# A recurrence's gate and input sums as three fp32r products, spread over sixteen slots

### What is the reference?

```python
def step(carry, xs):
    r, state = carry
    qt, kt, vt = xs
    r = decay * r + kt * vt
    retained = (qt * r).reshape(B, D)
    inp = retained @ Wi.T + bi
    gate = sigmoid(inp @ Wg.T + bg)
    blended = gate * state + (1.0 - gate) * inp
    state = tanh(blended @ A.T + inp @ Bm.T)
    out = state @ Wo.T + bo
    return (r, state), out
```

### What does the change do?

The gate's product `inp @ Wg.T` and the input product `inp @ Bm.T` were four fp32 products each per span. Each of these becomes three fp32r products, of rounded (high) parts and remainders (low parts): high by high, low weights by high, high weights by low. ScalarE writes `inp_hi` in slot 8 and `inp` in slot 9 (before: `inp` in slot 8); GpSimd subtracts to get `inp_lo` at the start of its turn, ahead of `rstd_in`. The products are placed in finer grains over more slots; the scores move by a slot, and the turning of the output in two halves to slots 14 and 15. The `rest` products stay fp32, at slots 2, 8, 9 and 15. The weights' parts are made once ahead of the spans.

```diff
                 def turn(n, q):            # GpSimd
-                    i, o = n + 3, n - 1
+                    i, o, m = n + 3, n - 1, n + 2
+                    if here(m):
+                        pool.wait_ge(inp_ready, m * 4 + 4)
+                        pool.sem_inc(waited, 1)
+                        nc.gpsimd.tensor_tensor(inp_lo[q][:, :, :], inp[q][:, :, :], inp_hi[q][:, :, :], ALU.subtract).then_inc(inp_lo_ready, 1)
                     if here(i):
                         pool.wait_ge(aggr1, i * 2 + 2)
...
                     if isinstance(n, int) and n == -LEAD:
-                        pool.wait_ge(cast, 5)
+                        pool.wait_ge(cast, 6)
+                        nc.gpsimd.tensor_tensor(wg_lo[:, :, :], w["wg_t"][:, :, :], wg_hi[:, :, :], ALU.subtract).then_inc(w_lo_ready, 1)
+                        nc.gpsimd.tensor_tensor(bm_lo[:, :, :], bm_up[:, :, :], bm_hi[:, :, :], ALU.subtract).then_inc(w_lo_ready, 1)
+                        pool.wait_ge(cast, 7)
...
                        # ScalarE
-                def inputs(i, q):
+                def inputs_high(i, q):
                     act.wait_ge(inp_done, i + 1)
...
+                    for n in range(KB):
+                        nc.scalar.activation(inp_hi[q][:, n, :], in_i[:, n * W:(n + 1) * W], ACT.Identity, bias=cols["bi"][:, n:n + 1]).then_inc(inp_ready, 1)
+
+                def inputs(q):
                     for n in range(KB):
                         nc.scalar.activation(inp[q][:, n, :], in_i[:, n * W:(n + 1) * W], ACT.Identity, bias=cols["bi"][:, n:n + 1]).then_inc(inp_ready, 1)
...
                         if t == 8 and here(n + 2):
-                            inputs(n + 2, q)
+                            inputs_high(n + 2, q)
+                        if t == 9 and here(n + 2):
+                            inputs(q)
...
                        # TensorE
+                def sum_inputs(i, q, c):
+                    if c == 0:
+                        pe.wait_ge(inp_lo_ready, i + 1)
+                    n, k, part = c // 6, c // 3 % 2, c % 3
+                    lhs, rhs = ((bm_hi, inp_hi[q]), (bm_lo, inp_hi[q]), (bm_hi, inp_lo[q]))[part]
+                    nc.tensor.matmul(acc[q][:, n].rearrange("p t b -> p (t b)"), lhs[:, k, n * P:(n + 1) * P], rhs[:, k, :], start=(c == 0), stop=False, skip_group_check=True)
...
+                def gate_sums(i, q, quarter):
+                    if quarter == 0:
+                        pe.wait_ge(inp_ready, i * 4 + 2)
...
+                    products = [(lhs, inp_hi[q], n, k) for n in range(KB) for lhs in (wg_hi, wg_lo) for k in range(KB)]
+                    products += [(wg_hi, inp_lo[q], n, k) for n in range(KB) for k in range(KB)]
+                    for c in range(quarter * 3, quarter * 3 + 3):
+                        lhs, rhs, n, k = products[c]
+                        if c == 8:
+                            pe.wait_ge(inp_lo_ready, i + 1)
...
-                sums_in = {0: (0,), 2: (1,), 7: (2,), 8: (3,), 9: (4,), 11: (5,), 14: (6,), 15: (7,)}
+                inputs_in = {0: (0,), 1: (1,), 3: (2,), 8: (3,), 9: (4,), 10: (5, 6), 11: (7, 8), 12: (9, 10), 14: (11,)}
+                rest_in = {2: 0, 8: 1, 9: 2, 15: 3}
...
-                        if 3 <= t < 7 and here(n - 2):
-                            score(n - 2, (t - 3) // 2, (t - 3) % 2)
+                        if 4 <= t < 8 and here(n - 2):
+                            score(n - 2, (t - 4) // 2, t % 2)
...
-                            gate_sums(n + 2, q, (t - 10) // 2, t % 2)
+                            gate_sums(n + 2, q, t - 10)
...
-                        if t == 15 and here(n - 1):
-                            turn_out(n - 1)
+                        if t in (14, 15) and here(n - 1):
+                            turn_out(n - 1, t - 14)
```

More of the change, by code:

```diff
@@ L644, in recurrence @@
         inp = [sb(f"inp{q}", [P, KB, W]) for q in range(2)]
+        inp_hi, inp_lo = ([sb(f"inp{part}{q}", [P, KB, W], F32R) for q in range(2)] for part in ("_hi", "_lo"))
+        wg_hi, wg_lo, bm_hi, bm_lo = (sb(name, [P, KB, E], F32R) for name in ("wg_hi", "wg_lo", "bm_hi", "bm_lo"))
         gate = [sb(f"gate{q}", [P, KB, T, B]) for q in range(2)]
@@ L661, in recurrence @@
         xq_ready, xqt_done, ret_ready, inp_done, inp_ready = sem("xq_ready"), sem("xqt_done"), sem("ret_ready"), sem("inp_done"), sem("inp_ready")
+        inp_lo_ready, w_lo_ready = sem("inp_lo_ready"), sem("rec_w_lo_ready")
         z_done, th_ready, gate_ready, rest_ready, summed = sem("z_done"), sem("th_ready"), sem("gate_ready"), sem("rest_ready"), sem("acc_summed")
@@ L751, in rest_part @@
                     if not isinstance(i, int) or i > 1:
-                        dve.wait_ge(summed, i - 1)
+                        dve.wait_ge(summed, i * 4 - 4)
                     nc.vector.scalar_tensor_tensor(rest[q][:, h, :], th[:, h, :], -1.0, inp[q][:, h, :], ALU.add, ALU.mult).then_inc(rest_ready, 1)
@@ L799, in normalise3 @@
                     if later(i):
-                        dve.wait_ge(xft_done, i)
+                        dve.wait_ge(xft_done, i * 2)
                         dve.wait_ge(xf_saved, i * 16)
@@ L859, in _ @@
                 nc.scalar.activation(bm_up[:, :, :], w["bm_t"][:, :, :], ACT.Copy, scale=A_UP * UP).then_inc(cast, 1)
+                nc.scalar.activation(wg_hi[:, :, :], w["wg_t"][:, :, :], ACT.Copy).then_inc(cast, 1)
+                act.wait_ge(cast, 4)
+                nc.scalar.activation(bm_hi[:, :, :], bm_up[:, :, :], ACT.Copy).then_inc(cast, 1)
                 for i in range(2):
@@ L867, in turned @@
                 def turned(i):
-                    act.wait_ge(xft_done, i + 1)
+                    act.wait_ge(xft_done, i * 2 + 2)
                     if later(i):
@@ L879, in gate_of @@
                     nc.scalar.activation(gate[q][:, :, :, :].rearrange("p k t b -> p (k t b)"), flat(th[:, :, :]), ACT.Copy, bias=0.5 * UP, scale=0.5 * UP).then_inc(gate_ready, 1)
-                def inputs(i, q):
+                def inputs_high(i, q):
                     act.wait_ge(inp_done, i + 1)
                     if not isinstance(i, int) or i > 1:
-                        act.wait_ge(summed, i - 1)
+                        act.wait_ge(summed, i * 4 - 4)
                     act.sem_inc(waited_act, 1)
+                    for n in range(KB):
+                        nc.scalar.activation(inp_hi[q][:, n, :], in_i[:, n * W:(n + 1) * W], ACT.Identity, bias=cols["bi"][:, n:n + 1]).then_inc(inp_ready, 1)
+                def inputs(q):
                     for n in range(KB):
@@ L932, in project, with sum_rest @@
                             last.then_inc(y_done, 1)
[L934 to L938, removed]
+                def sum_inputs(i, q, c):
[4 more added lines that the diff above has]
+                    nc.tensor.matmul(acc[q][:, n].rearrange("p t b -> p (t b)"), lhs[:, k, n * P:(n + 1) * P], rhs[:, k, :], start=(c == 0), stop=False, skip_group_check=True)
+                def sum_rest(i, q, c):
+                    if c == 0:
                         pe.wait_ge(rest_ready, i * 2 + 2)
[L940 to L943, removed]
+                    n, k = c // 2, c % 2
+                    nc.tensor.matmul(acc[q][:, n].rearrange("p t b -> p (t b)"), a_half[:, k, n * P:(n + 1) * P], rest[q][:, k, :], start=False, stop=False, skip_group_check=True).then_inc(summed, 1)
                 def input_sums(i, n, k):
@@ L948, in input_sums @@
                         if later(i):
-                            pe.wait_ge(inp_ready, i * 2)
+                            pe.wait_ge(inp_ready, i * 4)
                     last = nc.tensor.matmul(in_i[:, n * W:(n + 1) * W], w["wi_t"][:, k, n * P:(n + 1) * P], ret[:, k, :], start=(k == 0), stop=(k == KB - 1))
@@ L952, in input_sums @@
                         last.then_inc(inp_done, 1)
-                def gate_sums(i, q, n, k):
-                    if n == 0 and k == 0:
-                        pe.wait_ge(inp_ready, i * 2 + 2)
+                def gate_sums(i, q, quarter):
+                    if quarter == 0:
+                        pe.wait_ge(inp_ready, i * 4 + 2)
                         if later(i):
                             pe.wait_ge(th_ready, i * 2)
-                    last = nc.tensor.matmul(in_z[:, n * W:(n + 1) * W], w["wg_t"][:, k, n * P:(n + 1) * P], inp[q][:, k, :], start=(k == 0), stop=(k == KB - 1))
-                    if n == KB - 1 and k == KB - 1:
+                        else:
+                            pe.wait_ge(w_lo_ready, 2)
+                    products = [(lhs, inp_hi[q], n, k) for n in range(KB) for lhs in (wg_hi, wg_lo) for k in range(KB)]
[4 more added lines that the diff above has]
+                            pe.wait_ge(inp_lo_ready, i + 1)
+                        last = nc.tensor.matmul(in_z[:, n * W:(n + 1) * W], lhs[:, k, n * P:(n + 1) * P], rhs[:, k, :], start=(c == 0), stop=False, skip_group_check=True)
+                    if quarter == 3:
```

(26 more changed lines are left out.)

### What did one profiled run look like?

One profiled execution on the slowest core, in us unless ns is written; L12 is line 12 of the kernel. 1 busy time (PEld: TensorE's weight loads), 2 busy tenths in 40 slices (PEclk: granted clock), 3 DMA queues, 4 the chain that ended last, 5 costly groups with the idle time before them and its releaser, 6 DMA issues. The chain is left out here.

```text
span 1066.7 us, 24879 instructions
## 1 busy us (share of the span) xinstructions
PE 925.7 (87%) x8915; PEld 779.6 (73%) x8915; DVE 665.1 (62%) x1949; ACT 382.6 (36%) x884; POOL 301.0 (28%) x368
## 2 busy tenths in 40 slices
PE   1889999999659999999999973599199999997985
PEld 0657777777337777787777762599199999997884
DVE  5447777877535667777766655666155555655884
ACT  1445455555222233333333320133044444442221
POOL 4113323333210010010100002577503322205773
PEclk9989999999758999999999965799599999998997
DMA  5398000000020001000000002122234544323553
GB/s 146 103 333 349 20 20 20 20 10 20 20 70 2 22 22 42 21 27 32 20 29 12 12 22 77 70 101 98 89 119 140 166 149 135 113 89 101 153 153 88
DMA packets 68491, 86.17 MB, mean 81 GB/s; under 512 B 8889, under 2 KB 60492, under 8 KB 67148
## 3 DMA queue, kind: packets, MB, share of 16 engines
q1 hardware_dynamic: 50786, 57.51, 16.6%
q0 software_dynamic: 6144, 16.79, 5.0%
q10 hardware_dynamic: 11498, 11.03, 3.1%
HBM read 43.22 MB, written 37.88 MB: 76 GB/s over the span
## 5 line engine op out<-in xcount | busy, mean ns | idle before, releaser
L995 PEld LDWEIGHTS bank<-blend_hi,a_part 128*128 128x128 f16 x3072 | 106.9, 97 | 55.5 <-DVE blend_hi L813 42.7
L904 ACT ACTIVATE state<-bank 128x32 f32<-128x32 f32 x256 | 50.5, 197 | 216.8 <-PE bank L995 214.1
L995 PE MATMUL bank<-blend_hi,a_part 128*128 128x16 f16 x3072 | 116.9, 170 | 8.5 <-DVE blend_hi L813 8.5
L813 DVE TENSOR_TENSOR blend_hi<-gate,state 128x32 f16<-128x32 f32 x256 | 49.2, 192 | 94.9 <-ACT state L904 94.3
L1587 POOL DMA_INDIRECT picked_rows<-expert_out,slot_rank x64 | 63.2, 988 | 63.7 <-POOLq L1405 44.5
L1289 POOL DMA_INDIRECT dispatched<-tok,slot_rank x64 | 65.5, 1024 | 29.3 <-issue 19.2
L733 POOL TENSOR_SCALAR ve_in<-mv_in 128x2 f32<-128x2 f32 x16 | 3.5, 217 | 244.8 <-DVE mv_in L772 244.8
L995 PE MATMUL bank<-blend_lo,a_part 128*128 128x16 f16 x1024 | 64.1, 171 | 0.0
L1546 DVE TENSOR_TENSOR slots_x_lo<-bank,slots_x_hi 128x512 fp32r<-128x512 f32 x40 | 27.6, 691 | 57.3 <-ACT slots_x_hi L1502 57.3
L816 DVE TENSOR_TENSOR blend_lo<-blend,blend_hi 128x32 f16<-128x32 f32 x256 | 49.1, 192 | 9.0
L552 PE MATMUL bank<-fwd,xn 128*128 128x256 f32 x128 | 35.5, 425 | 15.9 <-DVE xn L423 15.9
(11 more groups left out here) (263 smaller groups left out, 2762.3 us busy)
## 6 DMA issues: line engine op xcount, KB each, us to landing
dispatched<-zeros SPq DMA_DIRECT2D x10, 1024.0 KB, 14.0
tok<-dispatched SPq DMA_DIRECT2D x40, 256.0 KB, 2.6
expert_out<-tok ACTq DMA_DIRECT2D x40, 256.0 KB, 2.2
resid<-in_x SPq DMA_DIRECT2D x16, 256.0 KB, 2.6
tok<-in_ctx_t SPq DMA_DIRECT2D x2, 2048.0 KB, 12.7
x_after_attention<-resid SPq DMA_DIRECT2D x16, 256.0 KB, 2.1
resid<-x_after_attention SPq DMA_DIRECT2D x16, 256.0 KB, 2.7
tok<-xf SPq DMA_DIRECT2D x16, 256.0 KB, 2.4
```

The lines of the kernel that those rows point to most:

```text
L813: nc.vector.tensor_tensor(blend_hi[:, :, :], gate[q][:, :, t, :], before, ALU.mult).then_inc(hi_ready, 1)
L904: nc.scalar.activation(state[q][:, :, t, :], acc[q][:, :, t, :], ACT.Tanh, scale=1.0 / (A_UP * UP)).then_inc(tanh_done, 1)
L995: last = nc.tensor.matmul(acc[q][:, m, t, :], a_part[i][:, k, m * P:(m + 1) * P], operand[:, k, :], start=False, stop=False, skip_group_ch ...
```

### How fast was the old version?

| what | value |
|---|---|
| time, median of 3 runs | 1064.55 us (1064.38 to 1067.03) |
| profiled execution, its own time | 1068.63 us |
| its span | 1066.7 us |
| TensorE / VectorE / ScalarE / GpSimd busy | 87% / 62% / 36% / 28% |
| first step of the recurrence | starts at 323.08 us |
| one span's steps 0 to 15 (460.57 to 480.15) | 19.58 us |
| in that span: VectorE reaches its first `xq` normalisation (slot 11) | 474.28 us |
| in that span: `blend_hi` of slot 12 | 474.88 us |
| GpSimd: subtracting a 128x512 fp32 tile (`a_rest`), ahead of the spans | 1.15 and 1.16 us |

### What was expected?

The prediction took the recurrence of 256 dependent steps in 16 spans as the bound. TensorE's saving, VectorE's stall and the pipeline's filling, -19 + 20 + 1.5 us, gave 1067 us, 8 times in 10 between 1054 and 1077.

### What happened to the run time?

Slower: a run takes 1.4% more time than it did.

| what | before | after |
|---|---|---|
| time, median | 1065.79 us (1064.38 to 1067.29) | 1078.41 us (1077.94 to 1086.03) |
| ratio to before, 95% interval | | 1.0135 [1.0087, 1.0183] |
| profiled execution, its own time / its span | 1068.63 / 1066.7 us | 1078.81 / 1077.0 us |
| first tanh of the 256 steps to the last one | 323.71 to 638.54 us | 322.95 to 649.94 us |

Slower, by 12.6 us. In the two profiled executions the 256 steps take 12.2 us longer (326.99 against 314.83); the rest of the program is the same within 2 us. Of these 12.2 us, 8.0 lie in the first 13 spans and 4.2 in the last three. Three of the four runs of the changed kernel took 1077.94 to 1078.81 us; the fourth, 1086.03 us, had a lower mean granted clock (0.90 of 2.4 GHz against 0.92).

The account below looks back on a forecast made before the run.

Parts of the forecast that it names:

- The subtraction ahead of rstd_in delays the normalisation, and with it slot 12's blend: GpSimd's order: rstd_in ends near 5.2 us after step 8, slot 12's blend starts near 5.6 to 5.8, not 4.13.
- this wait costs about 1.5 us a span: VectorE's stall ahead of slot 12's blend, in the 13 spans that prepare a later one: 19 to 20 us.
- TensorE saves 1.3 us a span: Cheaper fp32r products shorten slots 0, 3, 7, 11, 13 and 15: some 1.3 us a span, 19 us over some 14.5.
- without any stall the forecast had 1046 us: GpSimd's subtraction over in time, all the saving stays: about 1046 us; chance of faster by over 0.3% was 0.28.
- The forecast took 0.12 us for an fp32r product: On TensorE, fp32r products start every 0.12 us once streaming, two in 0.24; 24 a span replace eight fp32 products.
- Gain and loss cancel: Whole kernel: TensorE's saving and VectorE's stalls nearly cancel, -19 + 20 + 1.5, giving 1067 us.
- The 1 to 2 us put down for the filling of the pipeline: Ahead of step 0, where the same GpSimd order holds, the stall costs 1 to 2 us.

### Why the prediction missed the size

The main cause of the measured 12.6 us: GpSimd's new subtraction of inp_lo, 1.28 us a span, sits on VectorE's path and costs about 1.25 us in each of 13 spans, while the fp32r products save TensorE only 0.68 us a span, half of what was forecast. With the subtraction moved behind GpSimd's other work the kernel was level with before (1069.32 us, ratio 1.0011 [0.999, 1.0031]); with all but 2 of every 256 of its columns left out as well, the changed kernel took 1057.63 us (ratio 0.9906 [0.987, 0.9943]), 20.8 us less than as changed; put alone into the kernel before it cost 17.9 us (1085.83 against 1067.93, one run; 13 of them as 1.00 us in each of 13 spans, most of the rest in spans at a lower clock), a memset of the same length there nothing (1065.09, one run).

Point by point:

- *The subtraction ahead of rstd_in delays the normalisation, and with it slot 12's blend.* Right, and well timed: rstd_in was forecast to end near 5.2 us after step 8 and ended at 5.06 (479.51 against 474.45), and the blend of slot 12 was forecast at 5.6 to 5.8 and came at 5.43. With the small subtraction in the last place it came at 4.21 (432.87 against 428.66); the forecast had 4.13.
- *That this wait costs about 1.5 us a span.* A little high: steps 10 to 12 took 3.54 us, and 2.29 with the small subtraction, a stall of 1.25, some 16 us over 13 spans where 19 to 20 were forecast. By the rows, the wait for rstd_in accounts for all of it by itself, since rstd_in, `xq` and the blend of slot 12 come when they do whether or not anything else is held; no run has this wait alone in the changed kernel. But it hid a second cost, which the forecast didn't have: blend_hi of slot 11, issued inside the subtraction, is held until that ends (1.10 us instead of 0.19). In the changed kernel this moves 0.83 us of the stall one slot earlier and adds nothing that the wait wouldn't cost. It shows once the wait is gone: with rstd_in put first, the remedy that the forecast's mechanism suggests, the hold met the blend of slot 12, and a span took 19.68 us instead of 18.90, 0.78 lost.
- *TensorE saves 1.3 us a span.* This is the step that failed. Without any stall a span takes 18.90 us against 19.58: 0.68 saved, so that of the 19 us forecast for 14.5 spans some 9 weren't there (without any stall the forecast had 1046 us; with the small subtraction in the last place the kernel took 1057.63). The forecast took 0.12 us for an fp32r product, which is the price behind another fp32r product, and put down no cost for the ones placed singly in slots 1 and 3. Behind products of another kind an fp32r product took longer: 0.23 us behind the bf16 bias product of slot 1 (466.82 to 467.05) and 0.20 behind a step's fp16 products (475.95 to 476.15), both below. So from step 1 to 2 it takes 0.22 us more (forecast: nothing), from step 3 to 4 the added product gives back what the moved scores freed (forecast: 0.21 saved), and slot 10 with its five products takes 0.08 more. The other gains came nearly whole: 0.22 at slot 0 (forecast 0.28), 0.21 each at slots 7 and 15, 0.25 at slot 11 (forecast 0.28).
- *Gain and loss cancel.* They would have with a saving of 1.3 a span. With 0.68 saved and 1.25 lost, 0.57 is left over, 7.4 us over 13 spans; 7.96 were measured (264.44 us against 256.48). The 1 to 2 us put down for the filling of the pipeline don't show by themselves: the first tanh came 0.8 us earlier (322.95 against 323.71), with the fp32r products at work there too.
- *Nothing was put down for the last spans.* They took 4.2 us more, and this took the time past the range. TensorE's granted clock fell from 2.4 to 1.2 GHz a span earlier, in a span that still had its fillers. TensorE had just been idle 0.95 us, up to 601.66, while VectorE's blend was held by the subtraction: from 600.0 to 601.5 it was busy 0.66 us at full clock, from 601.5 to 603.0 the mean clock was 0.86, and from 603 to 615 it was 0.50, the lower level. With the full subtraction in the last place the clock fell in the same span, behind an idle time of 0.83 us up to 595.62, and the last three spans took 61.91 us, near the 62.55 of the changed kernel; with the small one they took 58.98, near the 58.35 of before. That the idle time brings the fall on isn't shown: earlier spans had it at full clock, and the kernel before with the subtraction added took 58.96 us for its last three spans and had its falls earlier.

TensorE in slots 1 and 9 of the changed kernel (the timeline; start, duration):

```profile
466.01 0.68 PE L947 MATMUL bank<-wxo_t,state 128*128 128x256 f32 x2
466.62 0.28 PE L949 MATMUL bank<-bias_parts,ones 3*128 3x256 bf16 x1
466.82 0.38 PE L958 MATMUL bank<-inp_hi,bm_lo 128*128 128x256 f32 x1
467.05 0.46 PE L1023 MATMUL bank<-blend_hi,a_part 128*128 128x16 f16 x12
...
475.84 0.26 PE L1023 MATMUL bank<-blend_lo,a_part 128*128 128x16 f16 x4
475.95 0.36 PE L958 MATMUL bank<-inp_hi,bm_lo 128*128 128x256 f32 x1
476.15 0.59 PE L964 MATMUL bank<-rest,a_half 128*128 128x256 f32 x2
```

The clock of the last three spans, one row for each, first before and then after (the length, the engines' busy times, and after POOL the granted clock as a share of 2.4 GHz):

```profile
580.19:599.68 19.49, 19.49 (x311) 14.94 (x311) 12.67 (x63) 7.25 (x25) 0.95 (x2) 1.00 0.05 16
599.68:621.06 21.38, 18.95 (x295) 14.74 (x295) 11.34 (x59) 5.69 (x22) 0.92 (x2) 0.71 0.04 14
621.06:638.54 17.48, 12.48 (x259) 9.79 (x260) 10.85 (x56) 4.97 (x19) 0.97 (x2) 0.70 0.01 2
```

```profile
587.39:609.27 21.88, 20.88 (x319) 17.33 (x319) 13.75 (x63) 7.88 (x28) 2.62 (x3) 0.85 0.04 14
609.27:632.94 23.67, 22.23 (x299) 17.44 (x300) 11.34 (x59) 5.70 (x22) 0.93 (x2) 0.57 0.04 14
632.94:649.94 17.00, 12.94 (x261) 10.12 (x262) 10.85 (x56) 4.97 (x19) 0.97 (x2) 0.70 0.01 2
```

In the changed kernel the mean clock is already down in the last but two (0.85 against 1.00), and lower in the last but one (0.57 against 0.71).

### What carries over to other kernels?

When work is handed to an engine that looks idle, price it by what it holds up as well as by its place in that engine's order: here GpSimd was 28% busy, and a 1.28 us subtraction there made rstd_in late and also stretched a 0.19 us blend by 0.9 us in 12 of the 16 spans. The two overlapped, so removing the wait for rstd_in alone gave back only 0.47 of the 1.25 us a span (20.15 to 19.68). Let such work fall where VectorE has nothing urgent that reads two SBUF operands, or give it to another engine (neither was tried here). And a small product's price depends on what runs ahead of it: 0.12 us for an fp32r product behind its own kind, 0.20 to 0.23 behind a step's fp16 products or the bf16 one, so that spreading products singly over many slots gives back part of what the cheaper type gains.

### What did the runs show of the hardware?

- A GpSimd subtraction of 128x512 tiles in SBUF held a VectorE instruction with two SBUF operands until it ended: blend_hi took 1.10 us inside it in the changed kernel, 0.97 with the subtraction behind the reciprocal deviations, 1.18 in the kernel before with the subtraction added. During a memset of 1.27 us it took 0.19. The Trainium skill's page "SBUF — State Buffer", section "Who interferes with whom", states that a VectorE instruction with two SBUF inputs contends with a GpSimd instruction that reads SBUF and not with one that only writes it; the traces agree, with those numbers.
- The Trainium skill's page "SBUF — State Buffer", section "Summary: rules for kernel authors", says of this pair that the one issued second is blocked until the first has finished. That fits the subtraction, where the blend ended within 0.05 us of it (478.56 against 478.52). It doesn't fit GpSimd's power of a 128x2 tile: in the changed kernel with the small subtraction in the last place, a blend_lo with two SBUF operands was issued at 430.91 inside a power from 430.80 to 431.51, and took its 0.19 us.
- A normalisation with a single tensor operand was held too. Ahead of the spans, where GpSimd makes the weights' low parts back to back, VectorE's two xq instructions took 2.61 us together, against 0.41 each in a span; they read two per-partition scalars from SBUF besides, and no run here isolates what in them is held. GpSimd and VectorE there, in the changed kernel:

```profile
300.07 1.26 POOL L751 TENSOR_TENSOR wg_lo<-wg_t,wg_hi 128x512 fp32r<-128x512 f32 x1
301.29 1.31 POOL L752 TENSOR_TENSOR bm_lo<-bm_up,bm_hi 128x512 fp32r<-128x512 f32 x1
```

```profile
300.14 2.61 DVE L788 TENSOR_SCALAR xq<-resid,mv_in,rstd_in 128x256 f32<-128x256 f32 x2 [1.24 <-POOL rstd_in L742]
```
